# Attention: the two parts of each unit's maximum made on VectorE instead of ScalarE

**Profiler page.** The page is one execution under the profiler, slowest core; times in us unless marked ns, Lnnn a source line. Parts: engine busy times, 40 slices in busy tenths (PEclk is TensorE's granted clock), DMA queues, the critical chain, the costliest instruction groups (busy, mean ns, idle before and its releaser), DMA issues. The chain is left out here.

```text
span 1232.5 us, 22681 instructions; the slowest of 8 cores (1212.7 to 1232.5 us)
## 1 busy us (share of the span) xinstructions
PE 1063.7 (86%) x7580; PEld 906.7 (74%) x7580; DVE 868.7 (70%) x1585; ACT 809.0 (66%) x2522; POOL 654.8 (53%) x801
## 2 busy tenths in 40 slices
PE   6389999999999998789977999999999979717998
PEld 5278888888888887679877888888888868614543
DVE  3443877787778678776776677877886785886754
ACT  3357788868877886467854886688777855603553
POOL 2241574857577667453847556665766674541000
PEclk9678999989999999888988999899999998957999
DMA  3032122303220322012210332032203220000000
GB/s 81 23 83 55 31 63 68 71 9 84 46 57 6 91 70 49 1 38 59 68 28 1 87 76 50 3 88 51 52 8 86 68 73 1 10 0 18 4 6 9
DMA packets 39346, 54.52 MB, mean 44 GB/s; under 512 B 11136, under 2 KB 28992, under 8 KB 39104
## 3 DMA queue, kind: packets, MB, share of 16 engines
q1 hardware_dynamic: 38912, 52.48, 18.2%
q10 hardware_dynamic: 320, 0.59, 0.2%
HBM read 5.84 MB, written 1.05 MB: 6 GB/s over the span
## 5 line engine op out<-in xcount | busy, mean ns | idle before, releaser
L1129 PE MATMUL bank<-kv_part,pick 128*128 128x256 f32 x1536 | 248.5, 299 | 0.7 <-ACT pick L901 0.7
L1293 DVE TENSOR_TENSOR k_selected<-bank,tok_queries 128x256 f32<-128x256 f32 x256 | 106.3, 420 | 144.8 <-ACT v_sel L804 144.7
L1129 PEld LDWEIGHTS bank<-kv_part,pick 128*128 128x128 f32 x1536 | 206.9, 195 | 1.1 <-ACT pick L901 1.1
L1108 PEld LDWEIGHTS bank<-v_block_mean,prob_t 128*128 128x128 f32 x1536 | 198.0, 198 | 12.7 <-issue 9.8
L1390 DVE TENSOR_REDUCE o_tok<-v_prod 128x128 f32<-128x512 f32 (+2 forms) x124 | 184.6, 1508 | 25.3 <-POOL v_prod L768 24.7
L1108 PE MATMUL bank<-v_block_mean,prob_t 128*128 128x34 f32 x1536 | 196.5, 274 | 4.7 <-ACT prob_t L893 3.7
L1280 DVE TENSOR_REDUCE c_scores<-bank 128x2 f32<-128x512 f32 (+1 forms) x192 | 132.0, 687 | 77.7 <-PE bank L1059 76.3
L571 POOL TENSOR_TENSOR v_prod<-v_sel,exps 128x512 f32<-128x512 f32 x124 | 134.2, 1082 | 96.8 <-DVE o_tok L1390 70.5
L893 ACT ACTIVATE prob_t<-bank 128x512 f32<-128x512 f32 x192 | 115.1, 599 | 90.6 <-PE bank L1078 90.6
L726 POOL TENSOR_TENSOR v_prod<-tok_queries,tok_keys 128x256 f32<-128x256 f32 (+1 forms) x64 | 110.9, 1743 | 74.1 <-DVE f_scores L1269 72.8
L804 ACT ACTIVATE v_sel<-bank 128x256 f32<-128x256 f32 x256 | 98.5, 385 | 64.4 <-PE bank L1129 63.7
(11 more groups left out here) (273 smaller groups left out, 2297.6 us busy)
## 6 DMA issues: line engine op xcount, KB each, us to landing
q_stack<-q_parts SPq DMA_DIRECT2D x256, 128.0 KB, 2.3
k_stack<-k_part SPq DMA_DIRECT2D x256, 32.0 KB, 1.9
prev_keys<-tok_keys SPq DMA_DIRECT2D x32, 63.5 KB
prev_values<-tok_values_gates SPq DMA_DIRECT2D x32, 63.5 KB
w_in<-attn_w SPq DMA_DIRECT2D x4, 396.0 KB, 3.3
q_parts<-moe_w SPq DMA_DIRECT2D x1, 1024.0 KB, 5.5
image<-x ACTq DMA_DIRECT2D x4, 144.0 KB, 6.8
conv_w_raw<-conv_w SPq DMA_DIRECT2D x2, 288.0 KB, 5.4
```

The costliest lines, as they stand in the source:

```text
L1108: last = mm(PV[:, i * VW:(i + 1) * VW], prob_t[k % 2][:, tile_cols(f * len(tiles) + i)], vc[g][:, f, head, :], start=f == 0, stop=f == nk - 1)
L1129: last = mm(GA[n % 2][:, t * 2 * GD:(t + 1) * 2 * GD], pick[k % 2][:, tile_cols(f * len(tiles) + j - tiles[0])], cols, start=f == 0 and a ...
```

**Starting point.**

- time, median of 3 (range): 1234.56 us (1233.88 to 1234.6)
- profiled execution: time / span of its slowest core: 1234.3 us / 1232.5 us
- TensorE matmul, busy: 1063.7 us (86%)
- VectorE, busy: 868.7 us (70%), 1585 instructions
- ScalarE, busy: 809.0 us (66%), 2522 instructions
- GpSimd, busy: 654.8 us (53%)
- granted TensorE clock on that core, mean: 0.925

**Computes.**

```python
kc = kb.mean(3)
vc = vb.mean(3)
sc = jnp.einsum('bhsd,bhnd->bhsn', q, kc) * scale
cmask = blk_end[None, :] <= t[:, None]
pc = msoftmax(sc, cmask[None, None])
oc = jnp.einsum('bhsn,bhnd->bhsd', pc, vc)
...
sel_scores = jnp.where(not_own[None, None], pc, -1.0)
top_idx = jax.lax.top_k(sel_scores, NSEL - 1)[1]
...
sk = jnp.take_along_axis(kb, idxf, axis=2).reshape(b, H, s, NSEL * C, DH)
sv = jnp.take_along_axis(vb, idxf, axis=2).reshape(b, H, s, NSEL * C, DH)
```

**Patch.** Right behind the reduce that makes a unit's maximum, VectorE waits for it, copies it to the rounded part, waits again, and makes the rest with one subtraction over all tiles of the unit (with the sign that ScalarE's instruction gave it). ScalarE's function for the two parts and its call are removed. TensorE waits for the same semaphore as before.

```diff
-                def max_parts(gi, g, k):
-
-                    head, tiles, _ = unit(k)
-                    js = slice(tiles[0], tiles[-1] + 1)
-                    high, low = max_part[g]
-                    act.wait_ge(m["max_ready"], gi * UNITS + k + 1)
-                    copy(high[:, js, head], c_sc[g][:, 0, js, head]).then_inc(m["high_max"], 1)
-                    act.wait_ge(m["high_max"], gi * UNITS + k + 1)
-                    for j in tiles:
-                        last = nc.scalar.activation(low[:, j, head:head + 1], c_sc[g][:, 0, j, head:head + 1], ACT.Identity,
-                                                    bias=high[:, j, head:head + 1].bitcast(F32), scale=-1.0)
-                    last.then_inc(m["low_max"], 1)
...
-                    if one:
-                        max_parts(*one)
...
                     v.tensor_reduce(top, sc, X_AXIS, ALU.max).then_inc(m["max_ready"], 1)
+                    dve.wait_ge(m["max_ready"], gi * UNITS + k + 1)
+                    high, low = (part[:, tiles[0]:tiles[-1] + 1, head] for part in max_part[g])
+                    v.tensor_copy(high, top).then_inc(m["high_max"], 1)
+                    dve.wait_ge(m["high_max"], gi * UNITS + k + 1)
+                    tt(low, high.bitcast(F32), top, ALU.subtract).then_inc(m["low_max"], 1)
```

**Predicted.** The prediction took TensorE to bound the stretch where the change acts. Its terms summed as 1234.6 - 12 + 12, about 1234 us, range 1221 to 1247, with chances of 0.40 faster, 0.22 the same, 0.38 slower.

**Outcome.** The kernel now needs 4.3% more time.

| | before | after |
|---|---|---|
| time, median (range) | 1234.24 us (1233.88 to 1234.6) | 1287.51 us (1278.17 to 1295.74) |
| profiled execution: time / span of its slowest core | 1234.3 / 1232.5 us | 1278.17 / 1276.4 us |
| TensorE matmul, busy | 1063.7 us | 1087.6 us, for the same 7580 matmuls |
| VectorE, busy / instructions | 868.7 us / 1585 | 997.4 us / 1969 |
| ScalarE, busy / instructions | 809.0 us / 2522 | 689.1 us / 1818 |

The ratio is 1.043, with a 95% interval of 1.036 to 1.050: the kernel became 53 us slower, where no change was the centre of the forecast. In the profiled executions, core 2 before and core 7 after (whose span before was 1227.3 us), the span grew by 43.9 us.

The account below looks back on a forecast made before the run.

Parts of the forecast that it names:

- the cost of the two new instructions: On VectorE behind each unit's maximum: two dependent operations were put at 0.5 us per unit, some 96 us in all.
- the 12 us of relief: At TensorE's wait for ScalarE's parts of the maximum: about 12 of the 14.4 us were expected back.
- VectorE's 144.7 us of waiting for selected values: VectorE's idle time before selected values, which would come earlier: most of the added 96 us was to fit there.
- 11.5 us would show: Where the weighted sums run, VectorE has no gap: TensorE's 23 waits for the maximum would grow by 0.5 us each.
- The 1 or 2 us allowed for the norm: At the norm before a new layer's input: the added VectorE work may cost 1 or 2 us more.
- The slow side: VectorE's gapless stretch covers two or three maxima in each of 16 groups, adding 1.5 us each, 24 in all: 1247 us.
- The fast side: Earlier selected values let VectorE enter the gapless stretches of the weighted sums sooner: about 1222 us; faster had chance 0.40.

**Why the prediction was wrong.**

The main cause of the slowdown: VectorE's copy and its subtraction of two operands from SBUF (the memory of the tiles) wait while GpSimd adds, subtracts or multiplies tiles. The step of the prediction that failed is therefore the cost of the two new instructions, put at 0.5 us per unit; at the medians of their rows they would have taken 65 us in all, but their rows sum to 140.7 us, and the difference is that waiting. With the same values made by three small reduces instead, which have no such waits, the kernel took 1258.1 us in place of 1287.5 us, although VectorE then had one instruction more per unit. That is 29.4 us of the 53. The remaining 23 us came with VectorE's added load as such, net of what ScalarE's relief gave back: with ScalarE's parts kept and the reduces added as spare work, the kernel was 26.9 us slower than before. So a cost of the size forecast would still have ended above the stated range, and two other terms failed with it: the 12 us of relief, which did not come, and the longer busy time of TensorE's matmuls, which had no term.

The Trainium skill states the first mechanism on the page "SBUF — State Buffer", section "SBUF: two separate sides": VectorE and GpSimd share a port pair, which is an exclusive lock, taken by a VectorE instruction in a two-port mode or, against a GpSimd instruction that reads SBUF, with two SBUF inputs, and the loser blocks for the other's whole instruction. The trace agrees where GpSimd adds, subtracts or multiplies tiles: all 138 long rows of the copy and the subtraction end within 0.08 us of such a row's end. It differs for GpSimd's small instruction for the norm (128x8 numbers, 1.65 us): eight copies and seven subtractions ran inside it in 0.17 us each, so in this kernel not every GpSimd instruction blocks them for its whole length.

The same skill's page "VectorE: DVE Perf Modes", section "The perf-mode tier table", has a reduce run in the ordinary mode alone, and a copy of fp32 within SBUF in the doubled one. This case's rows fit that: the 384 reduces that write the parts took 156 to 173 ns without exception, beside copies of up to 2765 ns. In which mode an instruction ran, no row shows.

Point by point:

- **TensorE's wait for ScalarE's parts would go, and about 12 of its 14.4 us come back.** The wait went, to 3.3 us. The time mostly did not come back: where VectorE made the parts by reduces in either case, dropping ScalarE's instructions was worth 4.1 us (1262.2 to 1258.1), which the runs' scatter does not tell from nothing. TensorE's wait of 12.1 us for ScalarE's parts vanished there, and its wait for the maximum rose from 27.8 to 35.4 us. These rows suggest that TensorE, with one wait in a unit gone, reaches VectorE's maximum sooner and waits for that.
- **The two new instructions would cost 0.5 us per unit, 96 us of VectorE in all.** This is the step that failed most. The size was taken from two chained rows of 0.17 and 0.19 us at a moment in which they ran undisturbed. It holds for instructions that do not wait for GpSimd: with the reduces, 1.04 us pass from the maximum's start to the next other instruction of VectorE (166.65 to 167.69) where before it was 0.60, so 0.44 us. For the copy and the subtraction it does not hold: their rows sum to 140.7 us where 65 would do, and in one unit in the weighted sums, with GpSimd busy throughout, the pair took 2.1 us. The trace before had the sign: a VectorE copy of 128x32 in the softmax took 160 ns at the median and 1191 ns at the longest, with a mean of 440.
- **Most of it would fit into VectorE's 144.7 us of waiting for selected values, and 11.5 us would show.** Without the waits for GpSimd the place held, and nearly half of the cost was left out: with ScalarE's parts kept and three spare reduces added, the kernel took 26.9 us more. VectorE's wait for selected values shrank to 97.4 us there, so much of the load did find room. TensorE's waits for the maximum grew by 9.0 us (18.8 to 27.8) and for the weighted sums by 3.3 us (6.1 to 9.4), about what the forecast put there. But of the 25.3 us by which the profiled span grew, only 13.4 us are time in which TensorE does nothing; 11.9 us are longer busy time of the same matmuls, for which the sum had no term. The 1 or 2 us allowed for the norm before a new layer's input did not come: TensorE's wait there was 46.3 us before and 46.0 us after the change.
- **Left out: longer matmuls, at a lower clock.** In the profile of the change TensorE is not busy for 188.8 us of its span (1276.4 - 1087.6), before for 168.8 us, so 20.0 us are waiting; the other 23.9 us of the span's growth stand in its busy time, for the same matmuls, at a mean granted clock of 0.902 where it was 0.925. The gather's matmul took 307 ns at the mean, before 299. With the parts made by reduces on VectorE alone the same split is 9.5 us of waiting and 18.0 us of busy time. Every kernel here that made TensorE wait more than before had a lower clock on both dies: 0.927 before, 0.920 and 0.924 with the spare reduces, 0.910 and 0.913 with the parts by reduces, 0.906 and 0.903 after the change. That the waits lower the clock is not shown: no run held the waits fixed and changed the clock, and the total of the waits does not order the clocks, as the spare reduces left TensorE idle for longer (182.2 us) than the parts by reduces did (178.3 us) at a higher clock (0.917 and 0.905 on the two profiled cores).
- **The slow side was named, at 1247 us, as VectorE's gapless stretches covering two or three maxima per group.** The kernel that makes the parts by reduces comes nearest to that route; it took 1258 us, with TensorE's waits for the maximum up from 18.8 to 35.4 us. The route by which the change itself went to 1287 us was not on the list, so the range ended 40 us too low. The fast side, at 1222 us through earlier selected values, showed in no run.

What stays open: why TensorE's matmuls ran at a lower clock in the kernels with more work on VectorE, why GpSimd's small instruction for the norm let the copy and the subtraction pass, and whether the copy or the subtraction alone would have cost as much as both, since a subtraction behind a copy that has just waited meets the next GpSimd instruction.

**What to carry to other kernels.**

Before work moves to VectorE, look at what its instructions read and at what GpSimd does at that moment: a copy of four numbers per partition took up to 2.8 us here while GpSimd added, subtracted or multiplied tiles; a reduce that yields the same numbers took 0.16 us. In the trace, compare the shortest, the median and the longest duration of VectorE's small instructions; here a mean of twice the median was the sign of such a wait. And an engine's idle total is no store of room: on VectorE, which feeds TensorE in every unit, three small reduces (some 0.44 us per unit) cost 27 us although 144.7 us of waiting stood in its rows.

**What the hardware showed that was not expected.**

- A copy that rounds two or four numbers per partition, begun while GpSimd adds, subtracts or multiplies tiles, ends with that GpSimd instruction (56 of the 59 long copies) or with the next (3, the longest among them): up to 2765 ns instead of 172. A subtraction of that size took up to 1277 ns instead of 169. Reduces of the same size and place never left 144 to 173 ns, and 255 of 576 ran wholly inside such a GpSimd instruction.
- GpSimd's 1.65-us instruction on 128x8 numbers for the norm let them pass: eight copies and seven subtractions ran inside it at 0.17 us.
- The rows of such waiting instructions count as busy: VectorE's busy time rose from 868.7 to 997.4 us, and some 75 us of that rise is waiting that no idle column shows.
- The kernel after is less steady: its four runs spread over 17.6 us (1278.17 to 1295.74). Those of the three experiments spread over 6 to 8 us, and those of the kernel before over 0.7 us beside the change and 8.9 us beside the experiments. No run looked for the reason.
